# Last feed-forward stage: first layer computed turned, its matrix held still and loaded tile by tile

**Profile.** The page is one execution under the profiler, slowest core; times in us unless marked ns, Lnnn a source line. Parts: engine busy times, 40 slices in busy tenths (PEclk is TensorE's granted clock), DMA queues, the critical chain, the costliest instruction groups (busy, mean ns, idle before and its releaser), DMA issues.

```text
span 996.8 us, 20591 instructions
## 1 busy us (share of the span) xinstructions
PE 764.9 (77%) x6253; PEld 527.4 (53%) x6254; DVE 634.6 (64%) x2231; ACT 406.3 (41%) x986; POOL 328.8 (33%) x364
## 2 busy tenths in 40 slices
PE   3877667764498981449998999999898988889880
PEld 1555444453254440137676677767776755555550
DVE  4567687775455553247677788887868735544445
ACT  3354444433112111215555555555554443334334
POOL 1122112110232306572035455453031235744440
PEclk9888788865599995559999999999999989999995
DMA  9999000000099962383857576574636111222218
GB/s 196 300 396 361 13 2 9 12 12 17 22 287 342 344 187 60 98 202 119 246 184 189 146 195 154 161 184 142 174 131 177 40 47 54 81 60 66 55 48 253
DMA packets 118349, 143.65 MB, mean 144 GB/s; under 512 B 11218, under 2 KB 75864, under 8 KB 118006
## 3 DMA queue, kind: packets, MB, share of 16 engines
q1 hardware_dynamic: 108662, 125.17, 43.4%
q0 software_dynamic: 8448, 16.86, 5.9%
q10 hardware_dynamic: 1152, 0.52, 0.2%
HBM read 72.42 MB, written 44.89 MB: 118 GB/s over the span
## 4 chain that ended last, share of the span: by engine, by line
PE 51%; DVE 26%; issue 8%; DMA 7%; ACT 5%; POOL 1%; DVEq 1%; SPq 0%; POOLq 0%; ACTq 0%
PE banks L1895 6%; PE banks L1756 5%; DMA sb_S<-sb_mT 4%; PE bank L1676 4%; PE bank L1909 3%; PE bank L1797 3%; DVE sb_mx L1246 3%; PE bank L1782 3%; PE banks L1758 2%; DVE sb_hT L1117 2%; DVE sb_st L931 2%; PE bank L1784 2%; ACT sb_gT L760 2%; PE bank L1783 2%; PE bank L1559 2%
## 5 line engine op out<-in xcount | busy, mean ns | idle before, releaser
L1246 DVE TENSOR_REDUCE sb_mx<-banks 128x3 f32<-128x384 f32 x256 | 139.0, 555 | 75.3 <-PE banks L1758 71.1
L822 ACT ACTIVATE sb_PT<-bank 128x384 f32<-128x384 f32 x256 | 122.3, 489 | 127.4 <-PE bank L1784 124.8
L1756 PE MATMUL banks<-sb_S 120*128 120x256 f32 x512 | 127.9, 333 | 16.4 <-DMA sb_S<-parts 11.1
L557 POOL TENSOR_TENSOR sb_rs<-sb_ve,sb_mhalf 128x4 f32<-128x4 f32 (+1 forms) x32 | 34.4, 1074 | 248.6 <-DVE sb_ve L941 248.5
L600 POOL DMA_INDIRECT sb_R<-slots_out,sb_gidx x96 | 101.6, 1059 | 34.1 <-issue 26.8
L1782 PE MATMUL bank<-sb_S 122*128 122x256 f32 x256 | 103.0, 402 | 11.0 <-DMA sb_S<-sb_mT 10.1
L1756 PEld LDWEIGHTS banks<-sb_S 120*128 120x128 f32 x512 | 82.0, 201 | 31.3 <-DMA sb_S<-parts 12.5
L638 POOL DMA_INDIRECT rows_out<-sb_yd,sb_dest x72 | 70.0, 972 | 69.7 <-ACT sb_yd L870 40.1
L617 POOL DMA_INDIRECT rows_in<-sb_xg,sb_srow x64 | 63.4, 991 | 88.4 <-DVEq L1339 71.0
L1895 PE MATMUL banks<-sb_w1d,sb_xdT 128*128 x144 | 80.4, 641 | 0.8 <-ACT sb_xdT L860 0.8
L1758 PE MATMUL banks<-sb_maskq,sb_identb 128*128 128x256 bf16 x256 | 74.7, 292 | 0.0
(11 more groups left out here) (290 smaller groups left out, 1687.4 us busy)
## 6 DMA issues: line engine op xcount, KB each, us to landing
sb_S<-sb_RR SPq DMA_DIRECT2D x64, 384.0 KB
rows_in<-sb_zrow SPq DMA_DIRECT2D x8, 2080.0 KB, 23.8
sb_w1r<-w SPq DMA_DIRECT2D x32, 512.0 KB, 6.2
sb_w2r<-w SPq DMA_DIRECT2D x32, 512.0 KB, 7.4
sb_S<-parts SPq DMA_DIRECT2D x128, 96.0 KB
parts<-sb_qkh SPq DMA_DIRECT2D x32, 256.0 KB
sb_xd<-rows_in SPq DMA_DIRECT2D x72, 65.0 KB, 1.8
parts<-sb_qkl SPq DMA_DIRECT2D x16, 256.0 KB
```

What stands on the lines that cost most here:

```text
L822: act.activation(PT[:, i % 2, n, :], bank[4 + n % 2][:, P:512], ACT.Exp, scale=SCORE_SCALE).then_inc(s_exp, 1)
L1246: dve.tensor_reduce(m[:, n // GB, n % GB], bank[n % GB][:].rearrange("p (c n) -> p c n", c=4)[:, 1:4, :], AX.X, ALU.max).then_inc(s_maxr, 1)
L1756: pe.matmul(bank[b][:, c * 2 * P:(c + 1) * 2 * P], SQ[0:KM, 2 * r + h, n0:n0 + P], keys, start=(c == 0), stop=False, skip_group_check=True)
```

**Old kernel.**

| | before |
|---|---|
| median of three runs, us | 1002.52 (1000.87 to 1004.9) |
| the profiled execution: time, us | 998.61 |
| its span, us | 996.8 |
| TensorE matmul busy, us (share) | 764.9 (77%) |
| TensorE weight load busy | 527.4 (53%) |
| VectorE busy | 634.6 (64%) |
| ScalarE busy | 406.3 (41%) |
| GpSimd busy | 328.8 (33%) |
| chain that ended last: TensorE, VectorE | 51%, 26% |
| first layer of the stage (L1895), busy | 80.4 |
| activated rows (L1437), busy | 30.5 |
| second layer (L1909), busy | 49.0 |

**Computes.**

```python
# x: 4096 x 128 after the second attention; E, F, K = 8, 256, 2
logits = flat @ Wr.T
weights, ids = jax.lax.top_k(logits, K)
weights = jax.nn.softmax(weights, axis=-1)
...
h = jnp.einsum('nc,efc->nef', flat, W1)      # 512 hidden values a row
val, gate = (h[..., :F], h[..., F:])
act = val * jax.nn.silu(gate)
expert_outputs = jnp.einsum('nef,ecf->nec', act, W2)
out = jnp.einsum('nec,ne->nc', expert_outputs, router_weights)
```

**Modification.** The first layer is computed as its transpose. For each tile, four 128 x 128 parts of the expert's first matrix are the held operand and the turned rows stream through, so that the hidden values come out with the hidden index on the partitions. The activated rows are then already in the form that the second layer needs, and the turns and their copy go. The matrix no longer stays in SBUF for all experts: SyncE reads the tile's expert number and loads its 256 KB into a ring of four beside the tile's rows. A slot of the ring is taken again once the first layer of the tile four before is done. The 2 MB load of all eight matrices goes. The order on TensorE within a tile changes to second layer of tile t, first layer of t+2, turn of the rows of t+3.

```diff
@@ -314,7 +314,7 @@
         within1 = sb("within1", [P, E1, GT + 1])
         srow1 = sb("srow1", [P, 2, GT, K1], U32)
 
-        w1d = sb("w1d", [P, E1, 2 * F1])
+        w1q = sb("w1q", [P, NQ1, 2 * F1])
         w2d = sb("w2d", [P, E1, 2, P])
         counts = sb("counts", [P, 2, E1])
         ntile = sb("ntile", [P, E1])
@@ -333,7 +333,6 @@
         dest = sb("dest", [P, LAP1], U32)
         xdT = sb("xdT", [P, 2, P])
         sg = sb("sg", [P, 2, F1])
-        ac = sb("ac", [P, 2, F1])
         acT = sb("acT", [P, 2, F1])
         yd = sb("yd", [P, NQ1, P])
 
@@ -389,7 +388,7 @@
         s_tot, s_tiles = sem("s_tot"), sem("s_tiles")
         s_xmore, s_place, s_dest = (sem(n) for n in ("s_xmore", "s_place", "s_dest"))
 
-        s_sg, s_ac, s_acTp = s_q, s_k, s_g
+        s_sg = s_q
         s_acT, s_ydp, s_yd = (sem(n) for n in "s_acT s_ydp s_yd".split())
         s_choice, choice_from = s_w, 32 * NROUND
         s_scaled, ended = s_cross, NG
@@ -482,8 +481,6 @@
                     sp.dma_start(S[0:KR, :, 2 * r + h, :].bitcast(F32), RR[:].bitcast(F32)).then_inc(s_fill[h][r], 16)
                 sp.dma_start(S[KR:KM, :, 2 * r + h, :].bitcast(F32), parts[p, :, :, 2 * i + h, :].rearrange("s d n -> d s n")
                              ).then_inc(s_fill[h][r], 16)
-                if h == 0 and isinstance(g, int) and g == 1 and i == 4:
-                    sp.dma_start(w1d[:], W1t.rearrange("p (e n) -> p e n", e=E1)).then_inc(s_w2c, 16)
                 if h == 0 and isinstance(g, int) and g == 1 and i == 6:
                     sp.dma_start(w2d[:], W2t.rearrange("p (e c n) -> p e c n", e=E1, c=2)).then_inc(s_w2c, 16)
 
@@ -502,9 +499,11 @@
             def tile_in(t, q):
                 row = sp.value_load(tli[0:1, 1, bass.ds(t, 1)], min_val=0, max_val=E1 * REG - P)
                 sp.dma_start(xd[:, q, :], rows1_in[bass.ds(row, P), :]).then_inc(s_xs[q], 16)
+                e = sp.value_load(tli[0:1, 0, bass.ds(t, 1)], min_val=0, max_val=E1 - 1)
+                sp.dma_start(w1q[:, q, :], W1t.rearrange("p (e n) -> p e n", e=E1)[:, bass.ds(e, 1), :].rearrange("p o n -> p (o n)")).then_inc(s_xs[q], 16)
 
             def tile_after(t, q):
-                sp.wait_ge(s_xsTp, NPAIR + t - NQ1 + 1)
+                sp.wait_ge(s_h, NPAIR + t - NQ1 + 1)
                 stands_alone(sp)
                 sp.wait_ge(s_dest, t - NQ1 + 1)
                 stands_alone(sp)
@@ -1434,14 +1433,12 @@
 
             def d_act(t, p):
                 dve.wait_ge(s_sg, ended + t + 1)
-                dve.tensor_tensor(ac[:, p], bank[1 + p][:, 0:F1], sg[:, p], ALU.mult).then_inc(s_ac, 1)
-
-            def d_turn(t, p):
-                dve.wait_ge(s_acTp, ended + t + 1)
-                dve.tensor_copy(acT[:, p], bank[4 + p][:, 0:F1]).then_inc(s_acT, 1)
+                if not isinstance(t, int) or t >= 2:
+                    dve.wait_ge(s_ydp, t - 1)
+                dve.tensor_tensor(acT[:, p], bank[1 + p][:, 0:F1], sg[:, p], ALU.mult).then_inc(s_acT, 1)
 
             def d_dest(t, q, lap):
-                dve.wait_ge(s_xs[q % NQ1], 16 * (lap * (LAP1 // NQ1) + q // NQ1 + 1))
+                dve.wait_ge(s_xs[q % NQ1], 32 * (lap * (LAP1 // NQ1) + q // NQ1 + 1))
                 if q >= LAP1 or not isinstance(lap, int) or lap:
 
                     dve.wait_ge(s_yd, t - LAP1 + NQ1 + 1)
@@ -1451,7 +1448,6 @@
             def lap_of(lap, left=ND1):
                 for q in range(LAP1):
                     t = lap * LAP1 + q
-                    d_turn(t, q % 2)
                     if q + AHEAD < left:
                         d_act(t + AHEAD, q % 2)
                     if q + AHEAD + 1 < left:
@@ -1882,24 +1878,20 @@
             steps(pe, slots_of, 1, leave=1)
             last = Group(NG // 2 - 1, 1, 0)
 
-            pe.wait_ge(s_w2c, 96)
+            pe.wait_ge(s_w2c, 80)
             pe.wait_ge(s_tiles, 1)
 
             def d_in(t, q, lap):
-                pe.wait_ge(s_xs[q], 16 * (lap + 1))
+                pe.wait_ge(s_xs[q], 32 * (lap + 1))
                 pe.wait_ge(s_xsT, NPAIR + lap * NQ1 + q)
                 pe.transpose(bank[0][:, 0:P], xd[:, q, 0:P], ident).then_inc(s_xsTp, 1)
 
-            def d_hidden(t, p, e):
+            def d_hidden(t, p, q):
                 pe.wait_ge(s_xsT, NPAIR + t + 1)
-                pe.matmul(bank[1 + p][:], xdT[:, p], w1d[:, bass.ds(e, 1), :].rearrange("p o n -> p (o n)"), start=True, stop=True
-                          ).then_inc(s_h, 1)
-
-            def d_turn(t, p):
-                pe.wait_ge(s_ac, ended + t + 1)
-                for c in range(2):
-                    last = pe.transpose(bank[4 + p][:, c * P:(c + 1) * P], ac[:, p, c * P:(c + 1) * P], ident)
-                last.then_inc(s_acTp, 1)
+                for c in (2, 3, 0, 1):
+                    last = pe.matmul(bank[1 + p][:, c * P:(c + 1) * P], w1q[:, q, c * P:(c + 1) * P],
+                                     xdT[:, p], start=True, stop=True)
+                last.then_inc(s_h, 1)
 
             def d_out(t, p, e, first):
                 pe.wait_ge(s_acT, t + 1)
@@ -1920,23 +1912,22 @@
                     t, p = base + q, q % 2
                     if isinstance(t, int) and t in among:
                         among[t](last)
-                    d_turn(t, p)
+                    d_out(t, p, experts[q], first and q < 2)
                     if q + AHEAD < left:
-                        d_hidden(t + AHEAD, p, experts[q + AHEAD])
+                        d_hidden(t + AHEAD, p, (q + AHEAD) % NQ1)
                     if q + AHEAD + 1 < left:
                         d_in(t + AHEAD + 1, (q + AHEAD + 1) % NQ1, lap * (LAP1 // NQ1) + (q + AHEAD + 1) // NQ1)
                         if q + 1 < LAP1:
                             experts.append(expert(t + AHEAD + 1))
-                    d_out(t, p, experts[q], first and q < 2)
 
             among = {0: attended_in, 1: output1, 7: router_in, 8: logits1, 10: earlier1}
             values(last, ND - 1)
             d_in(0, 0, 0)
             d_in(1, 1, 0)
-            d_hidden(0, 0, expert(0))
+            d_hidden(0, 0, 0)
             turn_values(last, ND // 2 - 1)
             d_in(2, 2, 0)
-            d_hidden(1, 1, expert(1))
+            d_hidden(1, 1, 1)
             lap_of(0, first=True)
             for lap in range(1, AMONG // LAP1):
                 lap_of(lap)
```

**Effect.** Slower: a run takes 3.5% more time than it did.

| | before | after |
|---|---|---|
| median, us | 1000.96 (10 runs) | 1037.18 (9 runs, 1033.18 to 1039.77) |
| ratio to before | | 1.0352, 95% interval 1.0331 to 1.0372 |
| span of the profiled execution, us | 996.8 | 1034.3 |
| first row load of the stage, us from the span's start | 799.12 | 802.22 |
| landing of the last result scatter | 975.38 | 1012.61 |

What follows compares the result with a forecast made beforehand. The prediction took SyncE's instruction stream to set the last stage's pace: 19 us lost, less 3 us for the early part and tail and perhaps 1 us for the 2 MB load, 15 us net; 1017 us, range 1001 to 1032.

Steps and rivals of the forecast that it cites:

- The mechanism: Last stage, 72 tiles: a second address read and issue per tile passes the pace from TensorE to SyncE's instruction stream.
- with the waits about 2.4: SyncE's time per tile in the last stage: two transfers at 1.18 us, 2.3 us, with the waits about 2.4.
- 56 tiles x 0.34 = 19 us: Last stage, the 56 tiles after the routing work: each loses 0.34 us to SyncE's pace, 19 us lost.
- The 2.06 us: Last stage before the change: pace per tile, from a lap of eight tiles taken as 16.5 us.
- the 1017 forecast: Whole kernel: predicted time 1017 us, range 1001 to 1032; slower with chance 0.76.
- the 15 forecast: Whole kernel: net loss of 15 us, the 19 us lost less the small gains.
- TensorE's own gain: Last stage on TensorE: turns go, eight short products take 0.91 us; saves some 0.17 us a tile, up to 12 us.
- Transfer volume is not the limit: Last stage's loads: 321 KB a tile do not bound the pace.
- The way to the other side: SyncE reads the second address during the first issue, under 1.9 us a tile; 990 us; faster by over 0.5%: chance 0.14.
- The 3 us for the early tiles and the tail: First 16 tiles and last tile: VectorE loses a 0.42 us copy a tile, 3 us gained together.
- 1 us for the 2 MB load: Ahead of the attention's load: the 2 MB load no longer stands there, perhaps 1 us gained.

**Why the prediction was right in direction and too small by more than half.**

**The main cause.** SyncE's instruction stream became the pacemaker of the last stage. The change puts a second address read and a second issue into SyncE's program for each of the 72 tiles; a tile then takes 2.78 us, where it had taken 2.21 with TensorE setting the pace (both from the fifth tile's rows to the last's). With the second load at a fixed address, so that its read is gone, and all 256 KB a tile still loaded (of the wrong expert), the kernel took 1002.3 us in place of 1037.2; with the read kept and an eighth of the bytes loaded it took 1036.6. The loads alone, with the first layer in its old form, took 1038.2.

**The mechanism was forecast, and the direction: right.** The prediction said that the pace passes from TensorE to SyncE because reading an address costs far more than the 0.38 us of an issue. It had this from the kernel before, where it gave the distance of four row loads with no waits between them as 1.18 us. That is the first distance only; the other two are 1.12 and 1.10:

```profile
800.30 0.37 SPq L504 DMA_DIRECT2D sb_xd<-rows_in  x1
...
801.42 0.34 SPq L504 DMA_DIRECT2D sb_xd<-rows_in  x1
...
802.52 0.34 SPq L504 DMA_DIRECT2D sb_xd<-rows_in  x1
```

In the changed kernel the matrix's issue stands 1.17 us behind the rows' issue, and 0.39 us when its address is fixed: the read is worth 0.78 us. In the Trainium skill, "DMA: Bandwidth & Descriptors", section "Latency and other measured facts", the floor of a `tensor_load` stands at about 600 ns. In this trace the record of the load lasts 0.27 us, less than that, and the measurement decides; the 0.78 us holds the load together with the register work around it.

**The step that failed: "with the waits about 2.4".** This is SyncE's time for a tile. The prediction doubled the distance of the unwaited first loads to 2.3 (twice 1.18 would be 2.36; the first four tiles of the changed kernel, which have no waits, stand 2.30, 2.18 and 2.20 apart) and added 0.1 for all the rest. A tile took 2.78. The waits are about 0.15 us of it; what was not priced is the loop: with SyncE's 72 tiles written out, the same reads, waits and transfers stood 2.34 us apart in a steady stretch, 2.47 on average, and the kernel took 1016.1 us. With laps of eight tiles in place of four it took 1031.2 us, which puts a lap's end at about 0.5 us, 0.13 a tile; the rest of the loop is by difference the work with registers, and was not taken apart.

The term of the sum was 56 tiles x 0.34 = 19 us. From the 17th tile's row load to the last a tile took 2.17 us before (842.13 to 961.19) and 2.76 after (848.03 to 999.90): 55 distances, 32.8 us. The 2.06 us that the prediction subtracted was itself too small, since it divided the width of a 16.5 us stretch by eight where two laps began 17.1 us apart. With 2.17 in its place the forecast of 2.4 would have given 13 us. So it is partly luck that the kernel with the tiles written out came out at the 1017 forecast. Of the 22 us by which the distance of the two spans (37.5) exceeds the 15 forecast, 14 are this term; the other 8 are the small gains that the prediction put beside it, told below.

**TensorE's own gain: right in sign, too large.** Forecast was up to 0.17 us a tile, 12 us in all. With the turned form alone, the matrices resident (the one used chosen by its place in the ring, so of the wrong expert), the kernel took 992.2 us, 8.3 less than before, with a 95% interval of 5 to 12.5. In its steady chain a tile takes 1.80 us in place of 1.89. The eight products of 128 columns were priced at 0.91 us, from a projection of the same shape; with the second layer's 0.71 that is 1.62 us, and the two took 1.68 and 1.69 together, against 1.57 in the old form. The gain is clear of the noise and hidden here, since TensorE has time left: it is busy 69% of a lap of the changed kernel.

**"Transfer volume is not the limit": right.** With an eighth of the bytes the kernel took 1036.6 us against 1037.2; the DMA engines are busy 0.57 of a lap. This holds while SyncE sets the pace. With the read gone and all bytes loaded, the kernel was still 10 us slower than with the matrices resident (1002.3 against 992.2), and how much of that is bytes and how much the second issue stays open.

**The way to the other side** was that SyncE reads the second address while the first issue is under way, under 1.9 us a tile. It does not: the read starts 0.13 us after the issue ends (issue 881.69 to 882.03, read from 882.16), and the instructions of SyncE's program follow each other with no overlap in the chain that ended last.

**The 3 us for the early tiles and the tail, and 1 us for the 2 MB load,** came to less than nothing by the two profiles. From the first row load to the 17th tile's it took 43.0 us before and 45.8 after, 2.8 us lost; SyncE's four lines are 32% of the chain from 813 to 848 us. From the last tile's row load to the last result scatter it took 12.1 and 10.6 us, 1.5 us gained. With the 32.8 us between them this makes up the 34 us of the stage. The first row load came 3.1 us later and not earlier; in the kernels measured here, with the 2 MB load and without it, it came at 799.1 to 806.2, so one profile each cannot show 1 us. Together these terms stand at 4 us lost by the two profiles, where the prediction had 4 us gained.

**What to carry to other kernels.**

An engine that only issues transfers has a pace too: count what it does for each tile, and take the distance between two issues in the steady loop, not the length of an issue. A transfer whose address is read from SBUF cost 1.1 to 1.2 us of the issuing engine's time here, with 256 KB as with 32, and one with a known address 0.4. Before a resident table is turned into a load per tile, hold the issuer's sum, loop included, against the pace of the engine that sets the time: here the turned form alone was worth 8 us, and the loads per tile that came with it cost 37 by themselves.

**What the runs showed of the hardware.**

- A loop on SyncE is dear beside its instructions. With registers in place of constants a tile of two issues and two waits took 2.78 us in place of 2.34, and a lap's end by itself about 0.5 us. The Trainium skill, "Advanced Engine Details and Errata", section "Control Flow Timing", puts a compare-and-branch at about 108 ns; the lap's end measured here is some five times that. It holds more than the branch, as further register instructions stand there in the chain; its longest single gap is 0.23 us (from 891.42).
- TensorE's granted clock falls at times in the changed kernel's last stage. Busy time by stretch, another lap of four tiles, and the 2.90 us behind a gap in TensorE's work:

```profile
892.06:903.92 11.86, 8.90 (x52) 7.61 (x52) 2.13 (x8) 3.08 (x13) 3.88 (x4) 0.86 0.45 129
...
905.60:908.50 2.90, 2.88 (x13) 2.89 (x14) 0.00 (x0) 0.00 (x0) 0.05 (x1) 0.50 0.50 139
```

The mean of the lap is 0.86 of 2.4 GHz, that is, part of it ran at the level of 1.2; in the lap shown earlier it was 1.00. In the second stretch it was 0.50, all of it at the level of 1.2 GHz. Timeline of TensorE in the changed kernel, one first layer after a gap of 2.27 us and one that runs at the full level:

```profile
905.62 1.22 PE L1901 MATMUL bank<-sb_w2d,sb_acT 128*128 x4 [2.27 <-issue]
...
906.63 1.91 PE L1892 MATMUL banks<-sb_xdT,sb_w1q 128*128 128x128 f32 x8
...
909.19 1.16 PE L1892 MATMUL banks<-sb_xdT,sb_w1q 128*128 128x128 f32 x8
```

At 1.91 us the same eight products take 1.65 times as long. It costs nothing there: from 902.8 to 911.9 us the chain that ended last holds SyncE's instructions and the gaps between them, and no work of TensorE.
